# Earlier last outputs in DVE's attention turn, and another order of the last attention turn and the first MLP turns

## The diff under test

In every attention turn with a front, DVE now does the first half of the values' tiles (`a_ == 0`) right after the outputs of pair 2, then the outputs of pair 3, then `moved`, then the masked keys, then the second half of the values' tiles. Turn 16 has a list of its own on PE, ACT, DVE and POOL: the MLP's group 0 is normalized ahead of the outputs on DVE, and ACT leaves out the tail of group 14. The tails' remaining steps of groups 14 and 15 are done in turns 2 and 3 of the MLP's loop. The residual rows of group 15 get a buffer of their own (`z.res`), and the MLP's scale and shift rows of group 1 are loaded ahead of the last gate rows.

```diff
@@ sync @@
+                if i == NG:
+                    second_scale(1)
+                    second_shift(1)
+                    sp.wait_ge(s["hs_ready"], NG * GT)
+                    second_rows(z.gb, 5, 0, "gb_loaded")
                 if mid:
                     if i >= 2:
                         sp.wait_ge(s["a_ready"], i - 1)
                     batch_rows(gb, 2, i - 1, "gb_loaded")
...
-                if mid:
+                if mid and i < NG:
                     if i >= 2:
                         sp.wait_ge(s["x1_ready"], (i - 1) * GT)
                     sp.dma_start(xb[:, :, :], row_group(k["x_dram"], i - 1)).then_inc(s["xb_loaded"], 16)
             sp.wait_ge(s["score_ready"], NG * EPAIRS)
+            sp.dma_start(z.res, row_group(k["x_dram"], NG - 1)).then_inc(s["xb_loaded"], 16)
@@ gpsimd, after the turns 0 to 15 @@
+            once(second.clip_u, 0)
+            scaled_y(NG - 1)
+            once(second.clip_u, 1)
+            scaled_norms(NG - 2)
+            gate_step(NG)
+            scaled_y(NG)
...
-                if i == 1:
+                if i == 2:
                     scaled_norms(NG - 1)
                     gate_step(NG + 1)
@@ tensor, turn @@
+                if i == NG:
+                    scores(0)
+                    scores(1)
+                    values(0)
+                    scores(2)
+                    values(1)
+                    scores(3)
+                    values(2)
+                    out_product(0)
+                    out_product(1)
+                    values(3)
+                    out_product(2)
+                    once(second.turn_u, 0)
+                    out_product(3)
+                    return
@@ scalar, turn @@
+                if i == NG:
+                    exponentials(0)
+                    exponentials(1)
+                    inverse_sums(0)
+                    exponentials(2)
+                    inverse_sums(1)
+                    exponentials(3)
+                    once(second.norms_u, 0)
+                    inverse_sums(2)
+                    once(second.scaled_u, 0)
+                    inverse_sums(3)
+                    once(second.turned_u, 0)
+                    squares_yo(NG - 1)
+                    return {"norms_a": norms_a, "tanh_parts": tanh_parts, "inverse": inverse, "scaled_a": scaled_a, "squares_yo": squares_yo}
@@ scalar, the MLP's loop @@
-            last_gate = turn(NG + 1)
+            gates = {2: turn(NG), 3: turn(NG + 1)}
...
-                if i == 2:
-                    last_gate["norms_a"]()
-                    last_gate["tanh_parts"]()
+                if i in gates:
+                    gates[i]["norms_a"]()
                 once(second.root_quad, i - 2)
                 once(second.inverse, i - 3)
                 once(second.turned_u, i - 1)
+                if i in gates:
+                    gates[i]["tanh_parts"]()
                 if i == 2:
-                    last_gate["inverse"]()
+                    gates[i]["squares_yo"](NG)
                 once(second.norms_y, i - 2)
-                if i == 2:
-                    last_gate["scaled_a"]()
+                if i in gates:
+                    gates[i]["inverse"]()
+                    gates[i]["scaled_a"]()
@@ vector, turn @@
+                if i == NG:
+                    once(second.norm, 0)
+                    once(second.modulate, 0)
+                    once(second.shift, 0)
+                    outputs(0)
+                    once(second.norm, 1)
+                    outputs(1)
+                    gated()
+                    once(second.modulate, 1)
+                    outputs(2)
+                    once(second.shift, 1)
+                    outputs(3)
+                    output_sums()
+                    return {"moved": moved, "moments": moments}
...
-                if not front and mid:
-                    outputs(3)
-                if tail:
-                    moved()
...
                     for a_ in range(2):
                         if a_ == 1 and mid:
                             outputs(3)
+                        if a_ == 1 and tail:
+                            moved()
+                        if a_ == 1:
+                            dve.wait_ge(s["qkt_ready"], i * (2 * C) + (C + 2))
+                            for par in range(2):
+                                nc.vector.tensor_scalar(kpar[:, 1, :, par, :], by_batch(bk[C + 1][:, :]), k["mask"][:, par:par + 1], None, ALU.mult).then_inc(s["kpar_dve"], 1)
                         for h in range(2):
@@ vector, the MLP's loop @@
-            last_gate = turn(NG + 1)
+            gates = {2: turn(NG), 3: turn(NG + 1)}
...
-                if i == 2:
-                    last_gate["gated"]()
+                if i == 3:
+                    gates[i]["gated"]()
...
-                if i == 2:
-                    last_gate["moved"]()
-                    last_gate["moments"]()
+                if i in gates:
+                    gates[i]["moved"]()
+                    gates[i]["moments"]()
```

More of the change, by code:

```diff
@@ L1841, in _ @@
                     batch_rows(gb, 2, i - 1, "gb_loaded")
[L1842 to L1846, removed]
                 if i < NG - 2:
@@ L1953, in _ @@
             clip_u(0)
-            for i in range(NG + 1):
+            for i in range(NG):
                 head, front, mid, tail = stages(i)
@@ L1972, in _ @@
                                            ALU.mult).then_inc(s["qk_ready"], 1)
-                if i == NG:
-                    once(second.clip_u, 0)
                 if head:
                     clip_u(i + 1)
[L1977 to L1980, removed]
+            once(second.clip_u, 0)
[4 more added lines that the diff above has]
+            scaled_y(NG)
             for i in range(NG + 4):
@@ L2054, in products, with out_product @@
                     last.then_inc(s["qkv_ready"], 1)
+                def out_product(j):
+                    if front and j == 0:
+                        pe.wait_ge(s["y_ready"], (i + 1) * GT)
+                    pe.wait_ge(s["o_ready"], (i - 1) * EPAIRS + j + 1)
+                    for c in range(C):
+                        last = nc.tensor.matmul(fB[:, j * D:(j + 1) * D], ot[:, c, 2 * j:2 * j + 2, :].rearrange("p e t -> p (e t)"), k["wo"][:, c, :],
+                                                start=(c == 0), stop=(c == C - 1))
+                    if j % 2:
+                        last.then_inc(s["yop_ready"], 1)
+                if i == NG:
[13 more added lines that the diff above has]
+                    return
                 if front:
@@ L2079, in turn_qk @@
                                 last.then_inc(s["qkt_ready"], 1)
[L2081 to L2089, removed]
                 if mid:
@@ L2094, in turn @@
                     scores(3)
-                if i == NG:
-                    once(second.turn_u, 0)
                 if head:
@@ L2256, in turn @@
                     inverse_sums(1)
-                if i == NG:
-                    once(second.norms_u, 0)
                 if front:
@@ L2263, in turn @@
                     nc.scalar.activation(rnh[:, :], rnh[:, :], ACT.Exp, scale=-0.5).then_inc(s["rn_ready"], 1)
-                if i == NG:
-                    once(second.scaled_u, 0)
                 if mid:
@@ L2284, in turn @@
                     turned_u(i + 1)
-                if i == NG:
-                    once(second.turned_u, 0)
                 if front:
@@ L2295, in turn @@
                     norms_u(i + 1)
-                if i == NG:
-                    squares_yo(i)
             turned_u(0)
@@ L2350, in gated @@
                     dve.wait_ge(s["xb_loaded"], (i - 1) * 16)
+                    held = z.res if i == NG + 1 else xb[:, :, :]
                     if i >= 3:
@@ L2357, in gated @@
                             dve.wait_ge(s["xa_ready"], (i - 2) * GT + j)
-                        nc.vector.tensor_tensor_reduce(out=junk4[:, :], in0=a[:, j, :], in1=xb[:, j, :], scale=1.0, scalar=0.0,
+                        nc.vector.tensor_tensor_reduce(out=junk4[:, :], in0=a[:, j, :], in1=held[:, j, :], scale=1.0, scalar=0.0,
                                                        op0=ALU.mult, op1=ALU.add, accum_out=sc["xa"][:, j:j + 1]).then_inc(s["xa_ready"], 1)
@@ L2382, in moved @@
                 def moved():
+                    held = z.res if i == NG + 1 else xb[:, :, :]
                     for j in range(GT):
                         dve.wait_ge(s["ab_ready"], (i - 2) * GT + (j + 1))
-                        nc.vector.scalar_tensor_tensor(x1_row(i - 2, j), xb[:, j, :], sc["A"][:, j:j + 1], x1_row(i - 2, j), ALU.mult, ALU.add).then_inc(s["x1_ready"], 1)
+                        nc.vector.scalar_tensor_tensor(x1_row(i - 2, j), held[:, j, :], sc["A"][:, j:j + 1], x1_row(i - 2, j), ALU.mult, ALU.add).then_inc(s["x1_ready"], 1)
                 def moments():
@@ L2397, in moments, with output_sums @@
```

(13 more changed lines are left out.)

## What the kernel has to compute

```python
residual = x
xn = layer_norm(logmap0(x))
xm = expmap0(xn * (1 + sc_msa) + sh_msa)
q = _to_heads(plin(xm, w_q, b_q))          # k and v alike; 16 heads of 16
...
scores = jnp.einsum('bhqd,bhkd->bhqk', qt, kt) / math.sqrt(HD)
attn = jax.nn.softmax(scores, axis=-1)
out_h = expmap0(jnp.einsum('bhqk,bhkd->bhqd', attn, vt))
attn_out = plin(_from_heads(out_h), w_o, b_o)
attn_t = g_msa * logmap0(attn_out)
x = mobius_add(residual, expmap0(attn_t))
residual = x
xn = layer_norm(logmap0(x))
xm = expmap0(xn * (1 + sc_mlp) + sh_mlp)
ff = plin(plin(xm, w_f1, b_f1), w_f2, b_f2)
ff_t = g_mlp * logmap0(ff)
return mobius_add(residual, expmap0(ff_t))
```

## Where the time went without the edit

| | us |
|---|---|
| median of 3 runs | 1180.72 (1180.56 to 1182.08) |
| profiled execution, its own time | 1183.83 |
| span of the profiled execution | 1182.0 |
| PE busy | 1011.8 (86%) |
| DVE busy | 972.6 (82%) |
| ACT busy | 856.0 (72%) |
| POOL busy | 558.0 (47%) |
| one attention turn (705.64 to 733.89) | 28.25 |
| PE, DVE, ACT busy in it | 26.43, 25.18, 23.73 |
| PE, DVE, ACT busy from 850 to 870 | 10.39, 11.43, 12.77 |
| PE, DVE, ACT busy from 890 to 916 | 12.78, 19.03, 20.67 |

### One profiled run, no edit

How to read it: one execution, slowest core, us unless ns; L and a number is a source line. 1 busy time by engine, 2 the same in 40 slices (tenths; PEclk the granted TensorE clock), 3 DMA queues, 4 the chain that set the end, 5 groups by cost and what they waited for, 6 DMA issues and landing times.

```text
span 1182.0 us, 23510 instructions
## 1 busy us (share of the span) xinstructions
PE 1011.8 (86%) x7688; PEld 654.5 (55%) x7688; DVE 972.6 (82%) x2211; ACT 856.0 (72%) x2322; POOL 558.0 (47%) x1009
## 2 busy tenths in 40 slices
PE   7999978886997579999999999999765888889966
PEld 7888863332453356666566666666542355555544
DVE  5888768998578768888888888888837899989973
ACT  3554458886895248888888888888657888888872
POOL 2345325553676424444444444443213476666754
PEclk9999989998799689999999999999878799899998
DMA  7111210342897544444444444444144555776534
GB/s 238 55 55 54 59 63 1 125 196 78 278 411 241 149 99 108 108 108 108 111 117 115 119 115 108 108 110 99 44 93 104 106 128 151 168 168 152 145 90 125
DMA packets 113677, 148.16 MB, mean 125 GB/s; under 512 B 9233, under 2 KB 99473, under 8 KB 112785
## 3 DMA queue, kind: packets, MB, share of 16 engines
q1 hardware_dynamic: 113008, 146.64, 45.3%
q10 hardware_dynamic: 544, 0.00, 0.0%
HBM read 111.22 MB, written 27.00 MB: 117 GB/s over the span
## 4 chain that ended last, share of the span: by engine, by line
PE 30%; DVE 14%; ACT 11%; issue 8%; POOL 2%; DMA 1%; SPq 0%; DVEq 0%; ACTq 0%; POOLq 0%
PE t_fB L2052 6%; PE t_fA L2052 6%; PE t_bk L1386 4%; PE t_bk L2021 4%; PE t_fB L1407 3%; DVE t_qk L2444 3%; DVE k_x L2386 2%; DVE t_vbd L2472 1%; PE t_bk L2077 1%; ACT t_vbd L1451 1%; PE t_fA L1369 1%; PE t_fB L2086 1%; ACT t_junk L1425 1%; ACT t_ysq L2178 1%; ACT t_vbd L1467 1%
## 5 line engine op out<-in xcount | busy, mean ns | idle before, releaser
L1386 PE MATMUL t_bk<-k_w12g,t_ut 128*128 128x512 f32 x256 | 126.2, 617 | 0.7 <-ACT t_ut L1507 0.7
L2052 PE MATMUL t_fA<-k_wqkv,t_ut 128*128 128x512 f32 (+1 forms) x256 | 91.5, 501 | 1.5 <-ACT t_ut L2148 1.5
L412 POOL TENSOR_SCALAR s_hleak<-k_hs,k_leak 128x128 f32<-128x128 f32 x126 | 47.1, 374 | 95.5 <-ACT k_hs L367 95.3
L2052 PE MATMUL t_fB<-k_wqkv,t_ut 128*128 128x512 f32 (+1 forms) x256 | 90.9, 498 | 0.0
L2021 PE MATMUL t_bk<-t_qbd,t_kpar 64*128 64x128 f32 x1024 | 76.4, 290 | 9.0 <-ACT t_qt L2184 4.6
L285 PE MATMUL s_gsum<-k_hs,k_w0t 128*128 128x128 f32 x504 | 77.6, 297 | 7.0 <-ACT k_hs L367 1.1
L2021 PEld LDWEIGHTS t_bk<-t_qbd,t_kpar 64*128 64x128 f32 x1024 | 64.0, 192 | 33.7 <-issue 10.4
L1386 PEld LDWEIGHTS t_bk<-k_w12g,t_ut 128*128 128x128 f32 x256 | 50.7, 199 | 53.9 <-issue 49.5
L745 ACT ACTIVATE a_silu<-a_pg,k_wxscale 128x512 f32<-128x512 f32 x96 | 65.0, 695 | 17.6 <-PE a_pu L710 17.4
L285 PEld LDWEIGHTS s_gsum<-k_hs,k_w0t 128*128 128x128 f32 x504 | 65.6, 190 | 20.8 <-ACT k_hs L367 20.2
L2373 DVE TENSOR_REDUCE t_hsum<-t_ysq 128x48 f32<-128x768 f32 x64 | 60.6, 946 | 14.8 <-ACT t_ysq L2178 14.8
(11 more groups left out here) (386 smaller groups left out, 2963.4 us busy)
## 6 DMA issues: line engine op xcount, KB each, us to landing
t_scb<-g_rows SPq DMA_DIRECT2D x64, 256.0 KB, 5.0
t_shb<-g_rows SPq DMA_DIRECT2D x64, 256.0 KB, 6.0
hidden_rows<-k_own SPq DMA_DIRECT2D x6, 1536.0 KB, 6.0
s_xrow<-in_x_dram SPq DMA_DIRECT2D x16, 512.0 KB, 3.6
b_xin<-in_x_dram SPq DMA_DIRECT2D x16, 512.0 KB, 4.3
x_rows<-b_xout SPq DMA_DIRECT2D x16, 512.0 KB, 6.4
t_xf<-x_rows SPq DMA_DIRECT2D x16, 512.0 KB, 5.2
t_qbd<-t_qt SPq DMA_DIRECT2D x64, 128.0 KB, 2.4
```

Of the source, the lines that this page charges most:

```text
L1386: last = nc.tensor.matmul(z.fW[:, j, :], z.ut[:, c, j * P:(j + 1) * P], k["w12g"][:, c, :], start=False, stop=(c == C - 1))
L2052: last = nc.tensor.matmul(dst[:, w0:w1], ut[:, c, j * P:(j + 1) * P], k["wqkv"][:, c, w0:w1], start=(c == 0), stop=(c == C - 1))
```

## Forecast, written ahead of the run

The prediction took the query blocks' path to the next scores as the attention turn's new limit. From 1180.7 us it took 10 for the turns and 7 net for the passage, giving 1163.5 us, range 1153 to 1173.

## Timing with the edit

Change in run time: -2.6%.

The changed kernel takes 1149.78 us (median of 4 runs, 1148.23 to 1151.56) against 1180.64 us for the kernel before on the same chip (1180.41 to 1182.08). The ratio is 0.9737, with a 95% interval from 0.9716 to 0.9757: 30.9 us faster. On another chip the same file took 1152.86 us against 1180.35 us, a ratio of 0.9766 (0.9746 to 0.9786), 27.5 us.

The account below looks back on a forecast made before the run.

Parts of the forecast that it names:

- The attention turns: Attention turns 2 to 14: PE's 1.50 us wait for the outputs of pair 3 goes; 0.8 us a turn, 10 us in all.
- the passage from attention to the MLP: From the last attention turn into the MLP: 12 us won, some 5 us given back, net 7 us.
- The range's lower end: 1153 us: the case of attention turns that win the whole 1.5 us.
- What limits the turn afterwards: Attention turn: next scores need the query blocks, landing at about 735.6 before scores at 736.40; new limit, gain 0.8 us a turn.
- The thirteenth turn of my sum: One of the 13 attention turns (2 to 14) forecast to gain 0.8 us each.
- the second wide product: PE in the passage: at 899.77 before, forecast at about 888; the first from 882.37 to about 873.
- 5 us given back: MLP turns holding a gate, now two: DVE idles 2.51 us for ACT ahead of an update; some 5 of 12 us lost.
- The reason I gave for the passage: Last attention turn, ACT: the tail of group 14 no longer stands between the exponentials; 12 us before the give-back.
- The way to a slower kernel: MLP turns 2 and 3: two gates hold ACT 10 us each while attention turns win nothing; near 1190 us, slower 0.04.

## Looking back

### Why the kernel became 31 us faster where 17 us were forecast

The forecast was 1163.5 us (its own terms, 1180.7 less 10 less 7, give 1163.7), with a range down to 1153; measured were 1149.8 us. The attention turns gave 18.0 to 18.6 us instead of 10, the passage from attention to the MLP 10.2 to 11.9 us instead of 7. The range's lower end allowed turns that win their whole wait of 1.5 us, 19.5 us in all, which is more than they won; what it did not allow was a passage that wins more than 7 us.

**The main cause, the place of the update in the attention turn.** VectorE used to do the residual update (2.13 us) ahead of the outputs of pair 3, for which TensorE waited 1.50 us in every turn. With this update alone put back into the changed kernel, the turn went from 26.9 us back to 28.25 us, the wait of 1.50 us came back, and the kernel took 1167.1 us. The masked keys, which moved with the update, kept their new place in that run and saved nothing by themselves. The new order of the turn alone, in the kernel before, gave 1161.1 us (1157.8 to 1166.5) against 1181.7 us. It shortens the attention turns by 18.0 us, more than half of the change.

**What limits the turn afterwards: named rightly, sized wrongly.** The forecast said that not all of the 1.50 us would be won, because the next scores need the query blocks, and their path (first half of the turning, copies, four issues, landing) does not shrink. The chain of waits after the change runs through that landing, though TensorE's own work is close behind: it is busy for 26.44 of the 26.9 us, and its products end 0.14 us ahead of the scores. The sizing failed. Before, the four issues ran from 730.60 to 733.17 and the next scores started at 736.40. I let the landing's 2.42 us begin at the end of the fourth issue, had the scores at 735.6, and so a gain of 0.8 us. In the chain of waits after the change these 2.42 us begin with the start of the fourth issue: first issue to landing is 4.40 us. Counted so from 730.60 it gives 735.0 and a gain of 1.4 us; the turn went from 28.24 to 26.91 us, by 1.33 us. The row that I had taken the 2.42 us from, a landing that starts at 849.76 before the change, had the fourth issue inside it too. This term, 0.8 us a turn instead of 1.33, is the first that was mis-sized: over twelve turns it is 9.6 us against 16.0 us.

**One turn that gained more.** The thirteenth turn of my sum, from the query issues of turn 14 to those of turn 15, got 0.8 us like the others. It gained 2.33 us (32.46 to 30.13), since in turn 15 the old place of the update (2.05 us) also held VectorE's scale steps, ScalarE's root, and behind that the query copies. With the update alone put back it took 32.45 us again. The chain of waits of the kernel before shows it, and I didn't read it there.

**The passage: 10 to 12 us instead of 7 us.** With the passage changed alone the kernel took 1171.3 us against 1181.7 us. I forecast 12 us won by the second wide product and 5 us given back. The traces show 18.5 us won, as counted from the last turn's first scores, and 8.3 us given back up to the MLP's group 7. The give-back was too small in the forecast (I took VectorE's wait of 2.51 us ahead of one late update for each of two; it was 3.79 and 3.71 us), the gain much too small, so the net was too low by 3 to 5 us. The term that failed most is the second wide product, forecast at 888. I moved it little more than the first, because I priced only the short steps that leave ScalarE; before, it stood 17.4 us behind the first (882.4 to 899.8), and now some 11 us.

**The reason I gave for the passage was wrong.** I said that the tail of group 14 no longer stood between the exponentials. With this tail put back the kernel took 1151.9 us, and the changed kernel 1152.9 us on the same chip. What it costs in the last attention turn (the first wide product 5 us later) it gives back in the MLP's second turn. What wins is two other edits, counted by the stretch from the last turn's first scores to the MLP's group 7 (119.1 us before, 108.0 us with this tail put back). The new order on TensorE and ScalarE keeps the first turning of the MLP's rows behind work that is ready: with the old order there it was 113.8 us, and the kernel took 1156.1 us (on a chip where the kernel before took 1179.8). The other is the MLP's group 1, normalized between the outputs and squared ahead of the last output sums: with group 1 late it was 111.4 us, and the kernel took 1157.1 us on the same chip. So each gives a part of the 11.1 us, at least 3.4 us by single traces that spread by 2 us; how the rest divides between them, and whether the later tail of group 15 or the new order of the transfers has a share, stays open. The granted clock between the last turn's first scores and the first wide product went from 0.66 to 0.91 as well. Its share isn't shown: where the passage was left as before, the clock there was 0.76 in one trace and 0.66 in another, and the stretch took 119.0 and 119.1 us.

**What is not the change's.** The first profile shows 6.1 us less behind the MLP's group 7. Another execution of the same changed kernel had this stretch at 210.6 us, as before the change, with a granted clock of 0.93 instead of 0.97; and the kernel before with only its attention turn changed had it at 204.8 us, at 0.97. The gain is 27.5 us on one chip and 30.9 us on another, and the two stretches that the edits touch gave 28.4 and 30.4 us in two traces. Whether the change also makes the faster kind of execution more frequent was not settled.

**The way to a slower kernel** that I named, ScalarE held by the two late tails, exists: VectorE idles 3.79 us and TensorE 7.67 us around the first, 3.71 and 9.18 us around the second. It costs some 8 us and not the whole gain.

### What to carry to other kernels

When one engine waits for the last small step of a long list on another, look for a big block ahead of it that nobody needs yet: putting 2.1 us of update behind two short steps gave 1.33 us in each turn, with no step left out. Size the next limit from the trace's own interval, from the first issue to the landing's consumer, and not by adding durations from two views. At the seam of two stages let every engine take first what is ready, and don't credit a gain to work that has only been moved into a later, equally loaded turn.

### What the runs showed of the hardware

**Issues and landing overlap.** Four transfers of 128 KB in a row take 0.64 us each to issue on SyncE, and the landing that lets the scores go comes 2.43 us after the start of the last issue. With two of the four issued by ScalarE instead, its next activation was kept back by 1.40 us, and the turn grew from 26.9 to 27.74 us. The Trainium skill, "DMA: Bandwidth & Descriptors", section "Issuing engines are not separate DMA queues", says that starting transfers from several engines saves only the sequencer's time, "which is usually small relative to the DMA itself". Here that time was 2.56 us for four, as long as a landing, and taking half of it off SyncE did end the wait for the landing, but it cost more on ScalarE.

**VectorE beside GpSimd.** The same four updates take 2.13 us in the old place and 1.66 us in the new one. In the old place they begin at 727.97 while GpSimd's factor product runs until 728.63, and the first of them takes 0.94 us, the other three 0.47 us each. In the new place they begin at 720.13, after the product's end at 718.50. Now the values' first half begins under the product, at 718.11, and its first instruction takes 0.93 instead of 0.67 us. VectorE's busy time in a turn fell from 25.18 to 24.58 us. The Trainium skill, "SBUF — State Buffer", section "SBUF: two separate sides", says that VectorE and GpSimd share one pair of ports, held for a whole instruction, also for a VectorE instruction with two inputs in SBUF. The trace agrees in this: of these instructions only the one that begins under GpSimd's product is longer.

**One kernel, two clocks.** Two executions of the changed kernel differed by 6.0 us in the same stretch of the MLP, at granted clocks of 0.97 and 0.93, with VectorE's busy time equal (173.96 and 173.99 us). Over ten traces, of this kernel and of its variants, the stretch took 204.2 to 210.7 us. A single profile's difference of that size in this stretch says nothing of an edit.
